# The end of the attention and the first unit of the shared FFN as one written sequence per engine

## Chip, cores and metric

The kernel runs on one core of a Trainium2 chip. The metric is device time in microseconds of one execution; the number given is the median of several runs. The two kernels compute the same function.

## The reference

One transformer block over `x` of shape (2, 1024, 512), in fp32. A modulation `silu(c) @ wmod` gives six vectors per batch. Then:

```
h   = layernorm(x) * (1 + ca) + sa
q,k = elu(rope(h Wq + bq)) + 1, elu(rope(h Wk + bk)) + 1          16 heads of 32
v,g = h Wv + bv, sigmoid(h Wg + bg)
per chunk of 64 tokens: S += k^T v;  Z += sum k;  o = g * (q S) / (q Z + 1e-6)
x   = x + ga * (o Wo + bo)
h   = layernorm(x) * (1 + cb) + sb
router: softmax(h Wr), 4 of 32 experts per token, at most 64 tokens an expert
shared = (silu(h Wsg) * (h Wsu)) Wsd * sigmoid(h Wse)             hidden size 1408
out = x + gb * (shared + sum over chosen experts of w * expert(h)) expert hidden size 352
```

## The kernel before

**Two blocks.** The program has two blocks, `attention` and `ffn`, with a border between them at which all engines meet. The end of the first also waits until its stores have landed. Inside a block every engine has its own hand-written order of work, and semaphores tie them. A matrix value that needs precision is split into a high part (ScalarE, a cast) and a low part (VectorE, a subtraction), and a product (`product`) makes three matmuls for each pair of 128-row pieces: a product over 512 inputs is 12 matmuls.

**Attention.** 16 tiles of 128 tokens, alternating between the two batches, pass through a software pipeline. `step(j, b)` is step number 2j + b, and `lag(j, b, d)` names the tile d steps back: in one step the engines do the projections of tile i (`k`, `v`, `q`, `g`), the states and the numerators of tile i - 1, the turn of the output and the `o` projection of tile i - 2, the second layer norm of i - 2, and the turn of its result (`h2T`), the router and the stores of i - 3. `real` leaves out what has no tile. Tiles end with step (7, 1), so steps (8, 0), (8, 1) and (9, 0) hold less and less work. `run_steps` writes the steps for each engine; the last ones stand outside the loop, and `begin_ffn(0)`, `(1)`, `(2)` stand after steps (8, 0), (8, 1), (9, 0).

**Shared FFN.** The hidden 1408 are 11 chunks of 128, in groups of three; the 16 tiles are four sets of four. A unit is one group on one set: for each chunk a gate and an up product (12 matmuls each, 512 tokens wide), the middle product (`Silu` and cast on ScalarE, multiplication and low part on VectorE), then four down products, one per tile, which VectorE evacuates into `acc` (L1277). Unit u + 1 may overwrite the banks only after these evacuations. The weights of a chunk come as a gate/up load (512 KB) and a down load (256 KB) into one raw buffer in `rows`, are split, and land in `area`, where the projection weights of the attention lay. `begin_ffn` loads and splits the first of them and TensorE makes gate and up of chunk 0 ahead of the last step; the other five products of unit 0 run in the FFN block.

**Unit 0 in the FFN block.** SP issues the tables, the expert weights of the first pair (`load_gate_up(0)`, four loads of 704 KB, L1053), the down load of chunk 2 (L140, after the down split of chunk 1), `gb`, and the next pair's weights. ScalarE issues the next tokens (L143). VectorE, in its written order: middle of chunk 0, split of chunk 2, softmax of the router (L1319 to L1325), down split of chunk 1, middle of chunk 1, the 8 largest (L1329), down split of chunk 2 (L161), middle of chunk 2, their indices (L1334), two evacuations, masks (L1345 to L1350), two evacuations, weights. From unit 3 on the experts' work is woven between the products.

Names of the trace: `rows` the raw buffer, `area` the weights, `psum` all banks, `h_both` the result of the second layer norm (L695), `proj` L664 the start of the residual, `state` L585 the running state. L99 is the matmul of `product` for every use.

Of the kernel before, what the change touches and what calls it, by code (L numbers as in the profile page):

```python
# [9 lines left out]
F32 = mybir.dt.float32  # L10
# [8 lines left out]
P = 128  # L19
# [45 lines left out]
STATIC_TAIL = [(7, 0), (7, 1), (8, 0)]  # L65


def run_steps(eng, step, prepare=lambda part: None, begin_ffn=lambda part: None):

    prepare(0)
    step(-1, 0)
    step(-1, 1)
    prepare(1)
    step(0, 0)
    prepare(2)
    step(0, 1)
    prepare(3)  # L80
    step(1, 0)
    step(1, 1)
    with eng.Fori(*LOOP_J) as j:
        step(j, 0)
        step(j, 1)
    for j, b in STATIC_TAIL:
        step(j, b)
    begin_ffn(0)
    step(8, 1)
    begin_ffn(1)  # L90
    step(9, 0)
    begin_ffn(2)
# [10 lines left out]
class SharedFFN:  # L103
# [5 lines left out]
    def __init__(self, nc, io, scr, area, rows, psum, sem):  # L109
# [3 lines left out]
        self.ws = [cut(c * cols, cols).rearrange("p (s n) -> p s n", s=2) for c in range(GROUP)]  # L113
        self.hT = [self.token_view(cut(GROUP * cols, SUB * 2 * D)), None]
        used = GROUP * cols + SUB * 2 * D
        self.guT = [cut(used + c * 2 * D, 2 * D).rearrange("p (s t) -> p s t", s=2) for c in range(GROUP)]
        self.ws_raw, self.gu = rows[:, 0:3 * D], rows[:, 3 * D:4 * D]
# [8 lines left out]
        self.gate_mm, self.up_mm = sem("gate_mm"), sem("up_mm")  # L126

# [31 lines left out]
    def down_low(self, dve, n, c):  # L159
        dve.wait_ge(self.wdn_hi, n + 1)  # L160
        self.nc.vector.tensor_tensor(self.ws[c][:, 1, self.down_w], self.ws_raw[:, self.down_w],  # L161
                                     raw(self.ws[c][:, 0, self.down_w]), ALU.subtract).then_inc(self.wdn_lo, 1)

# [9 lines left out]
def attention(nc, io, scr):  # L173

    with ExitStack() as ctx:
# [34 lines left out]
        xhat = sb("xhat", [P, D])  # L210
# [94 lines left out]
        with nc.Block() as block:  # L305
            @block.sync
            def _(sp):
# [28 lines left out]

                def step(j, b):
                    if real(j, b, -2):
                        jn, bn = lag(j, b, -2)
                        wait_tile(sp, xhat_done, j, b, 0)  # L340
                        sp.dma_start(xin[bn], x_t[bn, jn]).then_inc(x_in[bn], 16)
                    if real(j, b, 3):
                        jl, bl = lag(j, b, 3)
                        wait_tile(sp, x2_done, j, b, 3)
                        sp.sem_inc(waited_sp, 1)
                        sp.dma_start(x2_tiles[bl, jl], x2[bl][:]).then_inc(x2_out[bl], 16)
                        wait_tile(sp, h2_done, j, b, 3)
                        sp.dma_start(scr["h2"][bl, jl][:, 0:D], h2[bl]).then_inc(h2_out[bl], 16)
                    if real(j, b, 1):
                        jl, bl = lag(j, b, 1)  # L350
                        wait_tile(sp, x2_done, j, b, 3)
                        sp.dma_start(xres[bl][:], x_t[bl, jl]).then_inc(xres_in[bl], 16)
                    if real(j, b, 3):
                        jl, bl = lag(j, b, 3)
                        wait_tile(sp, h2T_lo, j, b, 3)
                        sp.dma_start(scr["h2T"][bl, jl], raw(h2T[:]).rearrange("p s c t -> p (s c t)"))\
                          .then_inc(h2T_out, 16)

                def begin_ffn(part):
                    if part == 0:  # L360
                        sp.wait_ge(g_mm, NT)
                        sp.wait_ge(h2T_out, 16 * B * SUB)
                        shared.load_gu(sp, 0)
                        shared.load_tokens(sp, 0)
                    elif part == 1:
                        shared.load_gu(sp, 1)
                        shared.load_down(sp, 0)
                    else:
                        shared.load_gu(sp, 2)
                        shared.load_down(sp, 1)  # L370

                run_steps(sp, step, prepare, begin_ffn)
# [7 lines left out]
            def _(pool):  # L380
# [27 lines left out]

                def step(j, b):
# [4 lines left out]
                    if real(j, b, 2):  # L414
                        jl, bl = lag(j, b, 2)
                        pool.wait_ge(xres_in[bl], 16 * (jl + 1))
                        pool.tensor_tensor(xres[bl][:], xres[bl][:], mod["gabo"][:, bl, :], ALU.add)\
                            .then_inc(xg_done, 1)
                    if real(j, b, 1):
                        block_diagonal(j, b, 1)  # L420
                    if real(j, b, -2):
                        jn, bn = lag(j, b, -2)
                        wait_tile(pool, mv1_done, j, b, -2)
                        pool.sem_inc(waited_pool, 1)
                        pool.tensor_scalar(rs1[bn][:, 0:1], mv1[bn][:, 1:2], LN_EPS, None, ALU.add).then_inc(rs1_a, 1)
                        wait_tile(pool, rs1_a, j, b, -2)
                        pool.tensor_tensor(rs1[bn][:, 1:2], rs1[bn][:, 0:1], minus_half[:], ALU.pow)\
                            .then_inc(rs1_done, 1)
                    if real(j, b, 0):
                        sine(j, b, "q")  # L430
                    if real(j, b, 2):
                        jl, bl = lag(j, b, 2)
                        wait_tile(pool, mv2_done, j, b, 2)
                        pool.sem_inc(waited_pool, 1)
                        pool.tensor_scalar(rs2[bl][:, 0:1], mv2[bl][:, 1:2], LN_EPS, None, ALU.add).then_inc(rs2_a, 1)
                        wait_tile(pool, rs2_a, j, b, 2)
                        pool.tensor_tensor(rs2[bl][:, 1:2], rs2[bl][:, 0:1], minus_half[:], ALU.pow)\
                            .then_inc(rs2_done, 1)

                run_steps(pool, step)  # L440

            @block.scalar
            def _(act):
# [19 lines left out]

                def step(j, b):
                    if real(j, b, 3):
                        jl, bl = lag(j, b, 3)
                        wait_tile(act, h2T_mm, j, b, 3)
                        if real(j, b, 4):
                            act.wait_ge(h2T_out, 16 * (2 * j + b - 3))
                            wait_tile(act, r_mm, j, b, 4)  # L470
                        nc.scalar.copy(h2T[:, 0], bank[2][:].rearrange("p (c t) -> p c t", c=KC)).then_inc(h2T_hi, 1)
                    if real(j, b, 0):
                        exponential(j, b, "k")
                    if real(j, b, 2):
                        wait_tile(act, oT_mm, j, b, 2)
                        wait_tile(act, o_mm, j, b, 3)
                        nc.scalar.copy(oT[:, 0], bank[3][:].rearrange("p (c t) -> p c t", c=KC)).then_inc(oT_hi, 1)
                    if real(j, b, 1):
                        wait_tile(act, qT_mm, j, b, 1)
                        wait_tile(act, n_mm, j, b, 2)  # L480
                        nc.scalar.copy(qT[:], bank[3][:].rearrange("p (g t) -> p g t", g=NG)).then_inc(qT_done, 1)
                    if real(j, b, 0):
                        exponential(j, b, "q")
                    if real(j, b, -1):
                        jn, bn = lag(j, b, -1)
                        wait_tile(act, hT_mm, j, b, -1)
                        wait_tile(act, g_mm, j, b, 1)
                        nc.scalar.copy(hT[bn][:, 0], bank[0][:].rearrange("p (c t) -> p c t", c=KC)).then_inc(hT_hi, 1)
                    if real(j, b, 0):
                        wait_tile(act, g_out, j, b)  # L490
                        nc.scalar.activation(th[b][:], th[b][:], ACT.Tanh, scale=0.5).then_inc(tanh_done, 1)

                def begin_ffn(part):
                    if part < 2:
                        shared.gu_high(act, part, part)
                    else:
                        shared.down_high(act, 0, 0)

                run_steps(act, step, prepare, begin_ffn)

            @block.vector
            def _(dve):
# [95 lines left out]

                def step(j, b):
                    if real(j, b, 0):  # L600
                        wait_tile(dve, k_mm, j, b)
                        wait_tile(dve, feat_done["k"], j, b, 1)
                        nc.vector.tensor_tensor(y[:, D:2 * D], bank[0][:], bias_k[:], ALU.add).then_inc(k_out, 1)  # L603
                    if real(j, b, 0):
# [3 lines left out]
                    if real(j, b, 3):  # L608
                        jl, bl = lag(j, b, 3)
                        wait_tile(dve, h2T_hi, j, b, 3)  # L610
                        nc.vector.tensor_tensor(h2T[:, 1], bank[2][:].rearrange("p (c t) -> p c t", c=KC),
                                                raw(h2T[:, 0]), ALU.subtract).then_inc(h2T_lo, 1)
                    if real(j, b, 0):
                        rotated(j, b, "k")
                    if real(j, b, 0):
                        features(j, b, "k")
                    if real(j, b, 0):
                        wait_tile(dve, v_mm, j, b)
                        wait_tile(dve, s_mm, j, b, 2, 2)
# [1041 lines left out]
```

## Time and profile before

| what | value |
|---|---|
| runs | 957.54, 957.53, 956.47 us; median 957.53 |
| profiled execution | 954.27 us, span 952.5 us |
| granted TensorE clock, mean | 0.973 |
| TensorE busy | 871.3 us (91%) |
| VectorE busy | 531.1 us (56%) |
| ScalarE, GpSimd busy | 202.0 us, 229.8 us |
| TensorE in the chain that ended last | 48% of the span |

Times in the rows count from the start of the span. A releaser behind `<-` is what ended the idle time. `PEclk` is the granted clock in parts of 2.4 GHz, so 0.50 is 1.2 GHz. The slices are 23.8 us long. The FFN block begins at 428.9 us.

### The profile page before, as it was taken

The page shows a single profiled execution, that of the slowest core. Times are in us where ns is not written, and L with a number is a line of the kernel's source. Part 1 is how long each engine was busy: PE and PEld are TensorE (multiplying, and loading weights), DVE is VectorE, ACT ScalarE, POOL GpSimd, SP SyncE. Part 2 cuts the span into 40 slices and gives each one's busy share as a digit, 9 for nine tenths or more (in the row PEclk, how much of TensorE's full clock was granted, in tenths as well). Part 3 has the DMA queues.
Part 4 walks back from the last instruction along what each step waited for, and adds up shares of the span by engine and source line. Part 5 has one row for each costly group of instructions (what it writes and reads, how often), then busy time and mean ns, then how long its engine had stood idle before and what let it go on. Part 6 is the DMA issues. An engine that isn't in the chain of part 4 may idle for free.

```text
span 952.5 us, 12133 instructions
## 1 busy us (share of the span) xinstructions
PE 871.3 (91%) x4415; PEld 635.7 (67%) x4416; DVE 531.1 (56%) x893; ACT 202.0 (21%) x349; POOL 229.8 (24%) x221
## 2 busy tenths in 40 slices
PE   3578799999999999777999999999999999999996
PEld 1256677777777778656777576667576666666674
DVE  3867888898989887655662233122233222233357
ACT  2221222222222222214111222211222111121110
POOL 0112444443443444310001222221120221121110
PEclk9789999999999999878999999999999999999999
DMA  9800222111222111439327877786786885882574
GB/s 310 287 16 1 88 88 81 66 66 66 77 66 86 68 77 57 177 119 389 137 89 215 288 253 275 246 276 248 252 271 243 294 301 176 301 279 71 179 251 177
DMA packets 65132, 166.83 MB, mean 175 GB/s; under 512 B 12352, under 2 KB 12992, under 8 KB 64448
## 3 DMA queue, kind: packets, MB, share of 16 engines
q1 hardware_dynamic: 51328, 121.94, 36.4%
q10 hardware_dynamic: 8640, 31.46, 8.9%
q0 software_dynamic: 5120, 12.85, 5.7%
q8 instruction: 28, 0.46, 0.2%
q14 instruction: 16, 0.13, 0.0%
HBM read 140.25 MB, written 25.97 MB: 175 GB/s over the span
## 4 chain that ended last, share of the span: by engine, by line
PE 48%; DVE 4%; ACT 1%; issue 1%; DMA 1%; ACTq 0%; DVEq 0%
PE psum L99 34%; PE psum L1538 8%; PE psum L1558 5%; PE psum L1524 1%; DVE acc L1295 1%; DMA rows<-in_ws 1%; PE psum L1546 1%; DVE rows L1264 0%; ACT area L1170 0%; DVE area L1269 0%; DVE acc L1289 0%; DVE acc L1281 0%; DVE top_i L1334 0%; DVE wx_dn L1345 0%; DVE acc L1277 0%
## 5 line engine op out<-in xcount | busy, mean ns | idle before, releaser
L99 PE MATMUL psum<-area 128*128 128x512 f32 x1056 | 257.2, 399 | 9.3 <-DVE area L1269 7.4
L99 PEld LDWEIGHTS psum<-area 128*128 128x128 f32 x1056 | 197.8, 191 | 65.0 <-issue 24.4
L99 PE MATMUL psum<-area,hT 128*128 128x512 f32 x768 | 196.8, 405 | 16.5 <-DVE hT L683 15.6
L99 PEld LDWEIGHTS psum<-area,hT 128*128 128x128 f32 x768 | 141.1, 190 | 51.7 <-DVE hT L683 18.8
L99 PE MATMUL psum<-tokens,area 128*128 128x512 f32 x528 | 127.6, 395 | 1.2 <-DVE acc L1277 1.2
L1137 POOL DMA_INDIRECT x_scratch<-ye,row_of_slot x32 | 45.8, 1430 | 312.8 <-DVE ye L1311 219.0
L99 PEld LDWEIGHTS psum<-tokens,area 128*128 128x128 f32 x528 | 97.4, 188 | 25.9 <-issue 6.5
L1264 DVE TENSOR_TENSOR rows<-sil,psum 128x512 f32<-128x512 f32 x44 | 30.2, 687 | 132.5 <-PE psum L99 126.2
L1538 PE MATMUL psum<-wx_gu,xs 128*64 128x352 f32 x512 | 79.3, 462 | 0.0
L404 POOL TENSOR_TENSOR scratch<-scratch,sin_t 128x512 f32<-128x512 f32 x32 | 50.5, 1578 | 97.7 <-DVE scratch L603 95.9
L1538 PEld LDWEIGHTS psum<-wx_gu,xs 128*64 128x64 f32 x512 | 35.3, 137 | 39.7 <-issue 39.7
L1281 DVE SCALAR_TENSOR_TENSOR acc<-psum,sig,acc 128x512 f32<-128x512 f32 x48 | 35.6, 749 | 46.8 <-PE psum L99 46.8
L1163 ACT ACTIVATE sil<-psum 128x512 f32<-128x512 f32 x44 | 26.3, 598 | 137.2 <-PE psum L99 137.2
L1170 ACT CAST area<-rows 128x512 fp32r<-128x512 f32 x44 | 27.2, 619 | 124.5 <-DVE rows L1264 124.5
L396 POOL TENSOR_TENSOR blocks<-state,group_mask 128x528 f32<-128x528 f32 x32 | 42.2, 1318 | 42.2 <-DVE state L585 42.2
L460 ACT ACTIVATE scratch<-scratch 128x512 f32<-128x512 f32 x32 | 20.2, 631 | 135.9 <-DVE scratch L574 135.9
L1269 DVE TENSOR_TENSOR area<-rows,area 128x512 fp32r<-128x512 f32 x44 | 30.5, 693 | 30.2 <-ACT area L1170 30.2
L750 PE MATMUL psum<-scratch,c_silu 128*128 128x512 f32 x48 | 25.2, 678 | 23.9 <-DMA scratch<-in_wmod 23.9
L1303 DVE TENSOR_TENSOR xgu<-xg,psum 128x352 f32<-128x352 f32 x16 | 8.3, 522 | 69.5 <-ACT xg L1187 69.5
L99 PE MATMUL psum<-wo_hi,oT 128*128 128x512 f32 x128 | 46.1, 422 | 0.0
L1558 PE MATMUL psum<-wx_dn,xguT 128*64 128x512 f32 (+1 forms) x192 | 44.8, 601 | 0.0
L574 DVE TENSOR_TENSOR scratch<-scratch 128x512 f32<-128x512 f32 x32 | 36.6, 1145 | 5.0 <-POOL scratch L404 5.0
(146 smaller groups left out, 1009.5 us busy)
## 6 DMA issues: line engine op xcount, KB each, us to landing
wx_gu<-in_wg_x SPq DMA_DIRECT2D x32, 704.0 KB, 7.3
wx_gu<-in_wu_x SPq DMA_DIRECT2D x32, 704.0 KB, 9.4
wx_dn<-in_wd_x SPq DMA_DIRECT2D x32, 512.0 KB, 5.2
tokens<-h2T_scratch ACTq DMA_DIRECT2D x6, 2048.0 KB, 10.0
area<-h2T_scratch ACTq DMA_DIRECT2D x6, 2048.0 KB, 9.9
h2T_scratch<-h2T SPq DMA_DIRECT2D x16, 512.0 KB, 2.9
scratch<-in_wmod SPq DMA_DIRECT2D x6, 1024.0 KB, 5.6
wx_dn<-in_wd_x SPq DMA_DIRECT2D x32, 192.0 KB, 6.0
```

Source lines behind the costliest of these rows:

```text
L99: last = nc.tensor.matmul(out, l, r, start=start and n == 0, stop=stop and n == len(passes) - 1)
L396: pool.tensor_tensor(blocks[:, :, groups, :], state[bl][:, :, groups, :], group_mask[:].unsqueeze(1).unsqueeze(1).broadcast_to((P, 2, 2, SW)),
L404: pool.tensor_tensor(t2[:, qk[n]].rearrange("p (h e) -> p h e", e=DK), y[:, qk[n]].rearrange("p (h e) -> p h e", e=DK), sin_t[:, j, :].uns ...
L574: nc.vector.tensor_tensor(pairs(y), pairs(t1), pairs(t2)[:, :, ::-1], ALU.add)\
L1137: pool.indirect_dma_start(x2_rows, bass.IndirectOffsetOnAxis(row_of_slot[:, e:e + 1], 0), ye[h * CAP:(h + 1) * CAP, :], None, compute_op=A ...
L1163: nc.scalar.activation(sil[:], pair[c][0][:], ACT.Silu).then_inc(sil_done, 1)
L1170: nc.scalar.copy(guT[c][:, 0], gu).then_inc(gu_hi, 1)
L1264: v.tensor_tensor(gu, sil[:], pair[c][1][:], ALU.mult).then_inc(gu_done, 1)
L1269: v.tensor_tensor(guT[c][:, 1], gu, raw(guT[c][:, 0]), ALU.subtract).then_inc(gu_lo, 1)
L1281: v.scalar_tensor_tensor(acc[:, i], down_bank(u, r)[:], sig[:, i:i + 1], acc[:, i], ALU.mult, ALU.add)\
L1538: last = nc.tensor.matmul(ps[half, 0:F], xs[:, c, half], wx_gu[:, p % 2, h, n * XGU + c * F:n * XGU + (c + 1) * F], start=c == 0, stop=c = ...
L1558: last = nc.tensor.matmul(psY[half, :], xguT[0:k, c, half], wx_dn[0:k, h, c * D:(c + 1) * D], start=c == 0, stop=c == FX - 1)
```

## The change

Each engine gets a function `tail` that writes out, in one order, what steps (8, 0), (8, 1), (9, 0) held and most of unit 0 of the shared FFN. The bodies of `step` become named functions with the same instructions (`h2T_turn`, `residual`, `norm2` and so on), so that `tail` can call them. In it are gate 0, up 0, gate 1, up 1 and gate 2, the middle products of chunks 0 and 1, all gate/up splits and the down splits of chunks 0 and 1. Some turns use another psum bank. In the FFN block unit 0 keeps up 2, the middle of chunk 2, its down split and the down products; SP's order there is the same.

The gate/up load of chunk 0 is issued in step (7, 1), the tokens and the down load of chunk 0 right after it. For this the weights of chunk 0 lie over the `k` projection, the tokens over `k` and `v`, chunk 1 over `v` and `q`, chunk 2 over `q` and `g`. `xhat` is gone: norm1 writes `h_buf` in both of its steps. Its 2 KB per partition serve `sil`, which both blocks now use. The loads of chunk 3 are issued in unit 0.

```diff
-        self.ws = [cut(c * cols, cols).rearrange("p (s n) -> p s n", s=2) for c in range(GROUP)]
-        self.hT = [self.token_view(cut(GROUP * cols, SUB * 2 * D)), None]
+        tokens = SUB * 2 * D
+        at = lambda c: c * cols + (tokens if c else 0)
+        self.ws = [cut(at(c), cols).rearrange("p (s n) -> p s n", s=2) for c in range(GROUP)]
+        self.hT = [self.token_view(cut(cols, tokens)), None]
+        used = GROUP * cols + tokens
...
 # norm1 (VectorE); xhat, a tile of its own, is gone
-            wait_tile(dve, h_done, j, b, -1)
-            nc.vector.scalar_tensor_tensor(xhat[:], xin[bn], mv1[bn][:, 0:1], mod["ca1"][:, bn, :],
+        wait_tile(dve, hT_mm, j, b, 0)
+        nc.vector.scalar_tensor_tensor(h_buf[bn], xin[bn], mv1[bn][:, 0:1], mod["ca1"][:, bn, :],
...
 # SP
+        if last_step(j, b):
+            sp.wait_ge(xhat_done, NT)
+            shared.load_gu(sp, 0)
...
+    def tail():
+        sp.wait_ge(v_mm, NT)
+        sp.wait_ge(h2T_out, 16 * B * SUB)
+        shared.load_tokens(sp, 0)
+        sp.wait_ge(hT_mm, NT)
+        shared.load_down(sp, 0)
+        store_x2(8, 0)
+        shared.load_gu(sp, 1)
+        load_xres(8, 0)
+        store_h2(8, 0)
+        shared.load_gu(sp, 2)
+        store_h2T(8, 0)
+        shared.load_down(sp, 1)
+        store_x2(8, 1)
+        store_h2(8, 1)
+        store_x2(9, 0)
+        store_h2T(8, 1)
+        store_h2(9, 0)
+        store_h2T(9, 0)
...
 # GpSimd
+    def tail():
+        block_diagonal(8, 0, 0)
+        block_diagonal(8, 0, 1)
+        scaled_bias(8, 0)
+        scaled_bias(8, 1)
+        root2(8, 0)
+        root2(8, 1)
...
 # ScalarE
+        if last_step(j, b):
+            act.wait_ge(k_mm, NT)
+            shared.gu_high(act, 0, 0)
...
+    def tail():
+        act.wait_ge(qT_mm, NT)
+        qT_copy(8, 0, bank[1])
+        oT_high(8, 0)
+        h2T_high(8, 0, bank[2])
+        shared.down_high(act, 0, 0)
+        act.wait_ge(q_mm, NT)
+        shared.gu_high(act, 1, 1)
+        shared.gate_silu(act, 0, 0)
+        oT_high(8, 1)
+        h2T_high(8, 1, bank[3])
+        act.wait_ge(g_mm, NT)
+        shared.mid_high(act, 0, 0)
+        shared.gu_high(act, 2, 2)
+        shared.gate_silu(act, 1, 1)
+        h2T_high(9, 0, bank[3])
+        shared.mid_high(act, 1, 1)
+        shared.down_high(act, 1, 1)
...
 # VectorE
+        if last_step(j, b):
+            shared.gu_low(dve, 0, 0)
...
+    def tail():
+        running_state(8, 0, 0)
+        running_state(8, 0, 1)
+        oT_low(8, 0)
+        h2T_low(8, 0, bank[2])
+        shared.down_low(dve, 0, 0)
+        shared.gu_low(dve, 1, 1)
+        output(8, 0)
+        residual(8, 0)
+        oT_low(8, 1)
+        norm2(8, 0)
+        shared.mid_mult(dve, 0, 0)
+        logits_copy(8, 0)
+        shared.mid_low(dve, 0, 0)
+        residual(8, 1)
+        h2T_low(8, 1, bank[3])
+        shared.gu_low(dve, 2, 2)
+        norm2(8, 1)
+        logits_copy(8, 1)
+        shared.mid_mult(dve, 1, 1)
+        h2T_low(9, 0, bank[3])
+        shared.mid_low(dve, 1, 1)
+        shared.down_low(dve, 1, 1)
+        logits_copy(9, 0)
...
 # TensorE
+    def tail():
+        def gate_up(which, c):
+            pe.wait_ge(shared.wgu_lo, c + 1)
+            shared.multiply(which, c)
+
+        chunk_states(8, 0, 0)
+        chunk_states(8, 0, 1)
+        pe.wait_ge(shared.hT_in[0], 16)
+        pe.wait_ge(q_out, NT)
+        gate_up(0, 0)
+        pe.wait_ge(g_out, NT)
+        qT_turn(8, 0, bank[1])
+        oT_turn(8, 0)
+        h2T_turn(8, 0, bank[2])
+        numerators(8, 0)
+        pe.wait_ge(h2T_lo, NT - 2)
+        o_project(8, 0)
+        gate_up(1, 0)
+        oT_turn(8, 1)
+        router(8, 0)
+        pe.wait_ge(proj_done, NT - 1)
+        o_project(8, 1)
+        pe.wait_ge(oT_lo, NT)
+        h2T_turn(8, 1, bank[3])
+        pe.wait_ge(state_done, 4 * NT)
+        gate_up(0, 1)
+        router(8, 1)
+        gate_up(1, 1)
+        h2T_turn(9, 0, bank[3])
+        pe.wait_ge(shared.sil_done, 1)
+        gate_up(0, 2)
+        router(9, 0)
...
-        return [("gate", 1), ("up", 1), ("gate", 2), ("up", 2), ("down", 0), ("down", 1), ("down", 2), ("down", 3)]
+        return [("up", 2), ("down", 0), ("down", 1), ("down", 2), ("down", 3)]
...
 # ScalarE, FFN
     load_next_tokens(0)
-    gate(0, 0)
-    up(0, 0)
-    shared.gu_high(act, 2, 2)
+    gate(0, 2)
+    up(0, 2)
+    shared.load_gu(act, GROUP)
+    shared.down_high(act, 2, 2)
+    shared.load_down(act, GROUP)
     act.wait_ge(r_sub, 1)
     nc.scalar.activation(prob, prob, ACT.Exp).then_inc(r_exp, 1)
     nc.scalar.activation(sig[:], logits[:, :, E], ACT.Sigmoid).then_inc(r_sig, 1)
-    shared.down_high(act, 1, 1)
-
-    for u in range(ALL_UNITS):
-        if u:
-            load_next_tokens(u)
+
+    for u in range(1, ALL_UNITS):
...
 # VectorE, FFN
-    mult(0, 0)
-    low(0, 0)
-    shared.gu_low(dve, 2, 2)
-    softmax()
-    shared.down_low(dve, 1, 1)
-    mult(0, 1)
-    low(0, 1)
-    largest()
-    shared.down_low(dve, 2, 2)
     mult(0, 2)
     low(0, 2)
+    shared.down_low(dve, 2, 2)
+    softmax()
+    largest()
     indices()
     down(0, 0)
```

## Rows read from the trace of the kernel before

**Rows 1.** The page: busy share of TensorE in 40 equal slices, in tenths.
```profile
PE   3578799999999999777999999999999999999996
```

**Rows 2.** Busy time by stretch: each engine's us and instructions, PEclk, DMA, GB/s.
```profile
460.00:500.00 40.00, 39.47 (x204) 31.89 (x204) 21.45 (x33) 5.55 (x10) 0.00 (x0) 1.00 0.25 80
```

**Rows 3.** Waits of TensorE from 460 us on: total us, times, longest.
```profile
PE psum L99 <- DVE area L1269: 2.7, 3, 1.3
```

**Rows 4.** TensorE in order of time: start us, us, operation, [idle before, releaser].
```profile
392.67 0.91 PE L776 MATMUL psum<-v,scratch 64*128 64x132 f32 x8 [2.45 <-DVE state L585]
...
407.60 1.13 PE L737 MATMUL psum<-ident,h_both 128*128 128x128 f32 x4 [4.85 <-DVE h_both L695]
...
418.02 5.62 PE L99 MATMUL psum<-area 128*128 128x512 f32 x24
...
425.51 0.28 PE L99 MATMUL psum<-wr_hi,h2T 128*128 128x34 f32 x1 [1.40 <-DVE h2T L611]
...
428.93 13.56 PE L99 MATMUL psum<-area 128*128 128x512 f32 x48 [1.91 <-PEq L305]
...
450.25 7.31 PE L99 MATMUL psum<-area 128*128 128x512 f32 x24 [4.08 <-DVE area L1269]
458.76 2.99 PE L99 MATMUL psum<-tokens,area 128*128 128x512 f32 x12 [1.20 <-DVE acc L1277]
```

**Rows 5.** Busy time in stretches of 2 us, columns as in rows 2.
```profile
394.00:396.00 2.00, 2.00 (x12) 2.00 (x11) 1.16 (x3) 0.59 (x1) 2.00 (x2) 0.50 0.99 313
...
398.00:400.00 2.00, 2.00 (x6) 1.52 (x6) 0.00 (x0) 1.53 (x2) 0.00 (x0) 0.53 0.96 387
...
424.00:426.00 2.00, 0.60 (x6) 0.49 (x5) 0.93 (x2) 1.10 (x2) 0.00 (x0) 1.00 0.32 126
...
430.00:432.00 2.00, 2.00 (x6) 1.58 (x5) 0.63 (x1) 1.26 (x2) 0.00 (x0) 0.50 0.85 272
...
440.00:442.00 2.00, 2.00 (x11) 1.65 (x10) 0.69 (x1) 1.18 (x3) 0.00 (x0) 1.00 1.03 422
```

**Rows 6.** VectorE in order of time, 400 to 460 us.
```profile
401.73 0.69 DVE L664 TENSOR_TENSOR proj<-psum,mod_ga 128x512 f32<-128x512 f32 x1 [4.49 <-PE psum L99]
...
405.87 1.68 DVE L695 SCALAR_TENSOR_TENSOR h_both<-proj,rs,mod_sb 128x512 f32<-128x512 f32 x1 [0.83 <-POOL rs L437]
...
409.16 1.22 DVE L156 TENSOR_TENSOR area<-rows,area 128x1024 fp32r<-128x1024 f32 x1
...
434.83 0.68 DVE L1319 TENSOR_REDUCE small<-logits 128x16 f32<-128x512 f32 x1
...
447.44 0.69 DVE L161 TENSOR_TENSOR area<-rows,area 128x512 fp32r<-128x512 f32 x1 [2.91 <-ACT area L152]
...
452.73 1.41 DVE L1277 TENSOR_SCALAR acc<-psum,sig 128x512 f32<-128x512 f32 x2
...
454.27 2.50 DVE L1345 TENSOR_TENSOR wx_dn<-idx_f,tables 128x512 bf16<-128x512 f32 x4
...
457.87 1.40 DVE L1277 TENSOR_SCALAR acc<-psum,sig 128x512 f32<-128x512 f32 x2
```

**Rows 7.** ScalarE in order of time, 430 to 450 us.
```profile
433.68 1.28 ACT L1209 ACT_TABLE_LOAD   x1
...
446.72 0.62 ACT L152 CAST area<-rows 128x512 fp32r<-128x512 f32 x1 [4.42 <-DMA rows<-in_ws]
```

**Rows 8.** Issues of SP; then landing times of `wx_gu`, `rows`, `tokens` (issued 428.89).
```profile
430.69 1.53 SPq L1053 DMA_DIRECT2D wx_gu<-in_wu_x  x1
439.79 0.33 SPq L140 DMA_DIRECT2D rows<-in_ws  x1
...
DMA to landing us min/median/max: 8.3/11.4/15.4
...
DMA to landing us min/median/max: 3.2/4.6/6.9
...
DMA to landing us min/median/max: 15.1/15.1/15.1
```

More of the change, by code:

```diff
@@ L64, with last_step, run_steps @@
 LOOP_J = (2, 7)
-STATIC_TAIL = [(7, 0), (7, 1), (8, 0)]
-def run_steps(eng, step, prepare=lambda part: None, begin_ffn=lambda part: None):
+LAST = (7, 1)
+def last_step(j, b):
+    return isinstance(j, int) and (j, b) == LAST
+def run_steps(eng, step, tail, prepare=lambda part: None):
     prepare(0)
@@ L85, in run_steps @@
         step(j, 1)
[L86 to L92, printed above, removed]
+    step(7, 0)
+    step(*LAST)
+    tail()
 def product(nc, out, pairs, start=True, stop=True):
@@ L352, in step @@
-                        sp.dma_start(xres[bl][:], x_t[bl, jl]).then_inc(xres_in[bl], 16)
+                        load_xres(j, b)
                     if real(j, b, 3):
[L354 to L370, printed above, removed]
@@ L373, in _ @@
+                run_steps(sp, step, tail, prepare)
                 sp.wait_ge(gb_out, 32)
@@ L484, in step @@
                     if real(j, b, -1):
[L485 to L488, printed above, removed]
+                        hT_high(j, b)
                     if real(j, b, 0):
[L490 to L499, printed above, removed]
+                        tanh(j, b)
+                def tail():
[16 more added lines that the diff above has]
+                    shared.down_high(act, 1, 1)
+                run_steps(act, step, tail, prepare)
             @block.vector
@@ L723, in begin_ffn @@
-                def begin_ffn(part):
-                    if part < 2:
-                        shared.gu_low(dve, part, part)
-                    else:
-                        shared.down_low(dve, 0, 0)
-                run_steps(dve, step, prepare, begin_ffn)
+                        output(j, b)
+                def tail():
[22 more added lines that the diff above has]
+                    logits_copy(9, 0)
@@ L731, in _ @@
+                run_steps(dve, step, tail, prepare)
             @block.tensor
@@ new lines, in oT_turn, with router @@
+                def oT_turn(j, b):
+                    wait_tile(pe, o_done, j, b, 2)
+                    wait_tile(pe, qT_done, j, b, 2)
+                    transpose_tile(bank[3][:], o_buf).then_inc(oT_mm, 1)
+                def router(j, b):
+                    wait_tile(pe, h2T_lo, j, b, 3)
+                    wait_tile(pe, logits_done, j, b, 4)
+                    wait_tile(pe, o_done, j, b, 2)
+                    product(nc, psN[:, 1, 300:300 + RW],
+                            [((h2T[:, 0, c], h2T[:, 1, c]), (wr_hi[:, c], wr_lo[:, c])) for c in range(KC)])\
+                        .then_inc(r_mm, 1)
@@ new lines, in q_project, with qT_turn @@
+                def q_project(j, b):
+                    wait_tile(pe, k_out, j, b)
+                    project("q", bank[0][:], hT[b]).then_inc(q_mm, 1)
+                def qT_turn(j, b, into=bank[3]):
+                    jl, bl = lag(j, b, 1)
+                    wait_tile(pe, feat_done["q"], j, b, 1)
+                    for g in range(NG):
+                        last = nc.tensor.transpose(into[:, g * P:(g + 1) * P], feat[bl][:, g * P:(g + 1) * P],
+                                                   ident[:])
+                    last.then_inc(qT_mm, 1)
@@ new lines, in o_project, with hT_turn @@
+                def o_project(j, b):
+                    wait_tile(pe, oT_lo, j, b, 2)
+                    if not real(j, b, 3):
+                        pe.wait_ge(mod_ready, copies_before["gb"] + 4)
+                    project("o", bank[2][:], oT).then_inc(o_mm, 1)
+                def hT_turn(j, b):
+                    jn, bn = lag(j, b, -1)
+                    wait_tile(pe, h_done, j, b, -1)
+                    wait_tile(pe, q_out, j, b)
+                    transpose_tile(bank[0][:], h_buf[bn]).then_inc(hT_mm, 1)
@@ new lines, in g_project, with numerators @@
+                def g_project(j, b):
+                    wait_tile(pe, v_out, j, b)
+                    project("g", bank[1][:], hT[b]).then_inc(g_mm, 1)
+                def numerators(j, b):
+                    jl, bl = lag(j, b, 1)
+                    wait_tile(pe, qT_done, j, b, 1)
+                    wait_tile(pe, o_done, j, b, 2)
+                    wait_tile(pe, blocks_done, j, b, 1, 2, 2)
+                    for g in range(NG):
+                        for c in range(2):
+                            last = nc.tensor.matmul(psN[c * CS:(c + 1) * CS, g // 2, (g % 2) * SW:(g % 2 + 1) * SW],
+                                                    qT[:, g, c * CS:(c + 1) * CS], blocks[:, c, g, :],
+                                                    start=True, stop=True)
+                    last.then_inc(n_mm, 1)
@@ L797, in step @@
                     if real(j, b, 2):
[L798 to L800 removed]
+                        oT_turn(j, b)
                     if real(j, b, 3):
[L802 to L807 removed]
+                        router(j, b)
@@ L859 @@
+                run_steps(pe, step, tail, prepare)
 FCH = FS // P
```

474 lines of the change are left out of this document (247 added, 227 removed).

## The prediction

> **What bounds the kernel now.** I read the page first. TensorE is busy 9 tenths or more in most slices, with dips only at the start, in the stretch from about 388 to 460 us, and at the end [rows 1]. The table of stretches says the same: from 460 to 500 us TensorE is busy 39.47 of 40 us, at the full clock [rows 2], and the waits of TensorE after 460 us come to 2.7 us in all [rows 3]. So whatever the change does to the moment at which the second unit of the shared FFN starts (458.76 us, its first product [rows 4]) reaches the end one for one. The edit lies between 368 and 458.76 us, and I only have to find where that start goes.
>
> In TensorE's order of time [rows 4] the stretch has waits of 2.45 us (a VectorE result), 4.85 (VectorE, the second layer norm), 1.40, 1.91 (the border between the two blocks of the program), 4.08 and 1.20. After the longer ones the granted clock is at the lower level, 1.2 GHz: 0.50 at 394 to 396 and at 430 to 432, after idle times of 2.45 and 1.91 us; after the 1.40 it stayed at 1.00 [rows 4, 5]. A product of 12 matmuls takes 2.8 us at the full clock (5.62 for 24 [rows 4]) and about 5.1 at half (6 matmuls in each 2 us of 430 to 434, as [rows 5] counts them, with overlap).
>
> What ends last ahead of 458.76? Walk back on VectorE: the third evacuation of unit 0 at 457.87, behind the masks (454.27), two evacuations (452.73) and the search for indices, which began after `low(0, 2)`; that chain began with the low half of the third chunk's down weights at 447.44, which waited 2.91 us for ScalarE [rows 6], which had waited 4.42 us for the DMA until 446.72 [rows 7]. That load was issued at 439.79 and took 6.9 us; the last of the four 704 KB expert loads, issued at 430.69, took 15.4, so it landed at 446.1, and the small one, issued 9 us later, 0.6 us behind it [rows 8]. So unit 1 starts 458.76 - 446.72 = 12.0 us after this landing, and the landing is 446.72 - 428.89 = 17.8 us after the FFN block begins (call that moment T0; TensorE's first instruction there is at 428.93 [rows 4]). Now: T0 + 17.8 + 12.0.
>
> **Part 1, the new layout of the weights, and norm1.** Same bytes and same operations; the order `ws0, tokens, ws1, ws2` only lets the loads start earlier. norm1 writes `h_buf` at once instead of `xhat`: same count and size, and the wait for `hT_mm` that moves ahead was met a step earlier. Zero for steps before (7, 1). If that cover were gone, it would cost one VectorE operation of some 0.7 us per step, 16 times; nothing points to it.
>
> **Part 2, the tail (TensorE 388 us to T0).** The loads of chunk 0 and of the tokens now start near 370 and 375.5 us and are in by 386; they lie beside full TensorE work. `gu_low(0)` (1.22 us, the first row of that form in [rows 6]) goes ahead of the output of tile 14 on VectorE and delays it and the running state of tile 15 by 1.1. I followed the written order with the durations of the trace; each time is worked out:
> - running state of tile 15, first half, ready at 393.6 (392.5 now, plus 1.1). TensorE has idled since 388.7, 5 us, so it comes back at half clock: states to 394.6, gate of chunk 0 to 399.7 (5.1), three turns to 401.7, numerators to 402.8.
> - o of tile 14 waits for `h2T_low` of tile 13 on VectorE (403.2), ends 406.15; up of chunk 0 409.0; turn of tile 15 409.5; router 13 410.85; o of tile 15 413.8; turn of tile 14's h2 414.3; gate of chunk 1 417.15.
> - VectorE meanwhile: down low, gu_low(1) to 405.2, output to 406.95, residual 14 to 409.45 (2.5 us, its first row at 401.73 and the end of its aggregate before 404.3 [rows 6]), low half, norm2 to 412.3 (GpSimd's root in it, 405.87 is its row [rows 6]), first middle product to 412.95. Then `mid_low(0)` waits for ScalarE until 415.55, because `mid_high(0)` stands behind the copy of tile 14's turn; residual 15 could have begun at 413.8 and begins at 416.2. It ends 418.7, and `h2T_low(14)` 419.3.
> - router 14 waits for that: TensorE is idle 417.15 to 419.35, 2.2 us. Then router 1.35, up of chunk 1 2.85, turn .5, gate of chunk 2 2.85, router 1.35: 428.3 at full clock, and T0 some 0.7 us later, 429.0. If the 2.2 us bring the lower clock (1.91 did, 1.40 did not), this comes up to 3.1 us later, 432.0.
> So T0 is 429.0 to 432.0 against 428.89. I take 430.9, +2.0, as 2.2 is nearer to the row that fell but my gap is good only to 1 us. In return five of the six gate and up products are done ahead of T0 (now two). The gain is real work moved, and the question is who was waiting for it.
>
> **Part 3, unit 0 after T0.** SP's order there is untouched: tables, four expert loads (2.8 MB), then the down weights of chunk 2. The wait that held this last load back to 439.79 is gone, it issues at T0 + 3.4, but it still stands behind 2.8 MB on its queue, beside 2 MB of tokens on ScalarE's queue (15.1 us [rows 8]). In the trace loads of this queue land in the order of issue. I take T0 + 16.8: 1.0 less than now, since the third gate/up load and a down load are no longer in flight at T0; bounds 14.5 (5.3 MB at the 422 GB/s of 440 to 442 [rows 5], plus 1.9) and 18.5.
> The Trainium skill, "DMA: Bandwidth & Descriptors", section "Queues, rings and completion order", says that each DMA engine consumes a ring in order and takes turns between the rings of different issuers. The order of landing agrees. By that rule the added 512 KB load of chunk 3 on ScalarE's queue would also be served ahead of it, 1.2 us by the same rate, and I would have said T0 + 18.0.
>
> What is behind the landing is now longer. `down_low(2)` was moved ahead of `softmax()` and `largest()` on VectorE, and VectorE executes in order. From landing: high half and low half 1.4 (446.72 to 448.13), softmax 3.8 (434.83 to 438.64), ScalarE's table load (1.28 us [rows 7]), of which 0.35 is not covered, largest 1.6, indices 2.7 (450.02 to 452.7), two evacuations 1.35, masks 3.8 (454.05 to 457.87), third evacuation and hand over 0.9 [rows 4, 6, 7]: 15.9, against 12.0 now. Now the softmax and the maxima lie beside the DMA wait; after, `low(0, 2)` does, which is 2 us of work. +3.9, bounds +3 and +4.5.
>
> TensorE is early in unit 0: up of chunk 2 and 12 down matmuls end at T0 + 5.8, the other 24 (7.31 us for them [rows 4], up to 8.9) by landing + 10.3. It then idles 5 us until unit 1 instead of 1.20, so unit 1 begins at half clock. Slow stretches with TensorE busy went from 428.93 to about 434 and from 392.67 to about 400 (0.53 in 398 to 400 [rows 4, 5]); half of them is lost: 2.6 and 3.6, or nothing if the clock holds. I take 2.5. The three weight loads of chunk 3 issued early cost nothing else: they are wanted four units later.
>
> **Sum.** +2.0 (T0), -1.0 (landing), +3.9 (chain), +2.5 (clock) = +7.4 us. Against the profiled execution (954.27 us, span 952.5) 961.7; the median of the runs is 3.3 higher, 957.53, so 964.9.
>
> **Rivals.**
> A. The down weights land early (faster). If the small load passes the expert loads, it needs 3.4 + 3.2 (the landing of its like at 427.88, the least in [rows 8]) = T0 + 6.6. Unit 1 then starts at T0 + 22.5; with T0 429.0 at best 451.5, -7.3, and +2.5 for the clock: -4.8, 952.7. It turns to a gain when the landing is earlier than about T0 + 9. For: its issue is 5.6 us earlier than before, counted from T0. Against: landing in order of issue, every time I looked. 0.13.
> B. The tail is shorter than I have it (still slower, less). With no lower clock in the tail and a tighter chain T0 could be 426.5: -2.4 - 1.0 + 3.9 + 2.5 = +3.0, 960.5. For: up to 9 us of idle TensorE are in that stretch now. Against: the new order holds the critical turns behind a gate product. 0.2.
> C. Nothing measurable: terms cancel (T0 -2.4, landing at the lower bound -3.3, chain +3.9, clock +2): 957.7. 0.07.
> My forecast, with its own range 959 to 969 (all four terms between their bounds): 0.6.
> That the five products do not run ahead of T0 is no rival: their inputs are there.
>
> **Numbers.** What a measurement of this kernel can tell from no change is about 0.2%, 1.9 us. Faster: A, 0.13. Same: C and the low end of B, 0.09. Slower: 0.78. The range goes from 954.5 (much of A left out) to 969.5 (T0 at 432, landing at T0 + 18.5, clock 3.6: +12 leaves a little out above).
>
> **What would show it.** TensorE idle near 389 to 393.6 and half clock in the gate product after it; an idle time near 2 us ahead of router 14; T0 at 429 to 432; the third down load landing 15 to 18 us after T0, with VectorE idle until then and the softmax behind it; TensorE idle over 4 us ahead of unit 1 and a clock of 0.5 there; from unit 1 to the end the same duration as now but for the clock. Wrong if the load lands within 9 us of T0, if VectorE's softmax begins before it, or if T0 comes before 425.

## The result, and the profile after

The changed kernel takes 961.93 us in the median of eight runs (960.37 to 964.59), the kernel before on the same chip 957.67: a ratio of 1.0046 (95% interval 1.0034 to 1.0059), 4.3 us slower. The forecast was slower by 7.4, 964.9. The profiled execution took 961.83 us, near its median, with a span of 959.7; that of before (954.27) lay 3.3 us under its own median, so the two spans differ by 7.2 us and not by 4.3. Part of that is ahead of anything the change touches: the last `k` projection starts at 368.33 before and at 370.62 after.

The page's slices of TensorE and of its clock, to be held against [rows 1]:

```profile
PE   3579799999999999784799999999999999999996
...
PEclk9789999999999999897899999999999999999999
```

The dip moved: one slice now stands at 4 (about 432 to 456 us). TensorE in order of time, the lines that answer to [rows 4]:

```profile
396.09 1.25 PE L932 MATMUL psum<-v,scratch 64*128 64x132 f32 x8 [5.07 <-DVE state L686]
397.27 4.12 PE L100 MATMUL psum<-area 128*128 128x512 f32 x12
...
420.59 0.28 PE L100 MATMUL psum<-wr_hi,h2T 128*128 128x34 f32 x1 [2.15 <-DVE h2T L708]
...
430.00 5.68 PE L100 MATMUL psum<-area 128*128 128x512 f32 x24 [0.56 <-PEq L332]
449.33 8.04 PE L100 MATMUL psum<-area 128*128 128x512 f32 x24 [13.65 <-DVE area L166]
463.74 4.95 PE L100 MATMUL psum<-tokens,area 128*128 128x512 f32 x12 [6.38 <-DVE acc L1470]
```

The FFN block starts at 429.96 us (T0, SP's first issue). TensorE does `up` of chunk 2 and 12 down matmuls, then stands still for 13.65 us for the low half of the down weights, does the other 24, and stands still again, 6.38 us, for VectorE's evacuation. Then unit 1's first product takes 4.95 us instead of 2.99, at a granted clock of 0.50 (columns as in rows 2):

```profile
464.00:466.00 2.00, 2.00 (x5) 1.53 (x5) 1.32 (x4) 0.00 (x0) 0.00 (x0) 0.50 0.00 0
```

The chain that ended last says why all of this is late, read backwards from the product at 463.74 (start us, us, what):

```profile
431.78 0.53 SPq L1265
432.31 0.04 issue
432.36 15.55 DMA rows<-in_ws
447.93 0.63 ACT area L157
448.58 0.70 DVE area L166
...
449.68 1.28 ACT L1417
...
451.02 0.59 ACT wx_dn L1417
451.64 0.70 DVE small L1516
...
453.37 1.60 DVE wx_dn L1522 x16
455.00 2.69 DVE top_i L1527 x18
457.71 1.41 DVE acc L1470 x2
...
459.25 2.51 DVE wx_dn L1538 x4
...
462.94 0.67 DVE acc L1470
463.61 0.14 issue
463.74 4.95 PE psum L100 x12
```

Two links carry it: the 256 KB load of chunk 2's down weights, 15.55 us from issue to landing, and behind it on VectorE everything from the low half to the third evacuation, with the softmax (L1516) and the maxima (L1522), which before lay beside that load. VectorE's own line shows the wait, 13.52 us (start us, us, [idle before, releaser]):

```profile
448.58 0.69 DVE L166 TENSOR_TENSOR area<-rows,area 128x512 fp32r<-128x512 f32 x1 [13.52 <-ACT area L157]
449.19 0.68 DVE L1512 TENSOR_REDUCE small<-logits 128x16 f32<-128x512 f32 x1
```

From unit 1 on nothing new waits; TensorE's waits after 470 us are 3.0 us (2.7 in [rows 3]):

```profile
PE psum L100 <- DVE area L189: 3.0, 3, 1.4
```

To separate the stretches I use five numbers from each trace: the last `k` projection to T0; T0 to the landing (the start of ScalarE's high half, which waits for it); landing to the first product of unit 1; how long that product takes; and from its start to the end of the span. All in us; each is a difference of two starts of rows, or a row's duration.

| kernel | k to T0 | T0 to landing | landing to unit 1 | first product | unit 1 to end |
|---|---|---|---|---|---|
| before | 60.56 | 17.83 | 12.04 | 2.99 | 493.74 |
| before, second profile | 60.60 | 17.17 | 12.05 | 4.54 | 495.29 |
| after | 59.34 | 17.97 | 15.81 | 4.95 | 495.96 |
| e1 VectorE's order undone | 59.20 | 17.75 | 10.07 | 2.99 | 493.94 |
| e2 down load first on SP | 62.13 | 7.37 | 15.82 | 5.04 | 496.09 |
| e3 filler on TensorE | 62.14 | 17.71 | 15.82 | 2.97 | 493.93 |
| e4 chunk 3's loads late | 59.16 | 16.70 | 15.47 | 5.46 | 496.55 |
| e5 swap in the tail | 58.55 | 17.79 | 15.82 | 5.11 | 496.06 |
| e6 several together | 58.24 | 7.44 | 9.28 | 36 matmuls 10.04 | 495.58 |
| e8 before, softmax late | 60.68 | 17.30 | 17.68 | 2.98 | 493.64 |

After against before: -1.2, +0.1, +3.8, and +2.2 in the last column: +4.9 us in the two profiles, +4.3 in the medians.

### The profile page after: what moved, and what is told of

Same layout as the page of the kernel before. It is cut to its first block, busy times and chain, and to the rows that moved or that the text cites. A ratio compares the mean times of both kernels' runs of the same rounds, so it can differ in the third digit from the quotient of the medians.

```text
span 959.7 us, 12135 instructions
## 1 busy us (share of the span) xinstructions
PE 869.2 (91%) x4416; PEld 633.8 (66%) x4416; DVE 529.4 (55%) x893; ACT 201.8 (21%) x349; POOL 230.3 (24%) x221
## 4 chain that ended last, share of the span: by engine, by line
PE 48%; DVE 3%; DMA 2%; issue 1%; ACT 1%; SPq 0%; ACTq 0%; DVEq 0%
PE psum L100 34%; PE psum L1725 8%; PE psum L1745 5%; DMA rows<-in_ws 2%; PE psum L1711 1%; DVE acc L1488 1%; PE psum L1733 1%; DVE rows L185 0%; ACT area L177 0%; DVE acc L1482 0%; DVE acc L1474 0%; DVE top_i L1527 0%; DVE wx_dn L1538 0%; DVE area L189 0%; DVE acc L1470 0%
## 5 line engine op out<-in xcount | busy, mean ns | idle before, releaser
L100 PE MATMUL psum<-area,hT 128*128 128x512 f32 x768 | 199.0, 408 | 14.9 <-DVE hT L775 13.9
```

Source lines behind the costliest of these rows:

```text
L100: last = nc.tensor.matmul(out, l, r, start=start and n == 0, stop=stop and n == len(passes) - 1)
```

## The experiments

Times are medians of runs beside the kernel before on the same chip; ratios are to that kernel with their 95% intervals. e1 to e4 shared one chip (before: 957.84), e5 to e8 another (957.21). "Against the changed kernel" compares ratios, which leaves about 1.5 to 2 us of uncertainty.

**e1, VectorE's order undone.**

```diff
                 low(0, 2)
-                shared.down_low(dve, 2, 2)
                 softmax()
                 largest()
+                shared.down_low(dve, 2, 2)
                 indices()
```

(On ScalarE the exp and the sigmoid go ahead of `down_high(2, 2)` in the same way; the down load of chunk 3 stays behind it.)

> The changed kernel with one thing undone: VectorE does the softmax and the 8 largest before the low half of chunk 2's down weights (ScalarE its exp and sigmoid before the high half), as before the change. Theory (the chain behind the landing got longer): the landing stays near T0 + 18.0 us, but behind it stand only 10.1 us (1.4 high and low half, 2.7 indices, 1.35, 3.8, 0.9) instead of 15.8: -5.7 us for unit 1, and TensorE idles about 1 us ahead of it instead of 6.4, so its first gate product takes 3.0 instead of 4.95: another -2. In all -7 to -8 against the changed kernel, 954.5, which is 3 us under the kernel before. Rival (TensorE's late down products or the tail set the start of unit 1): within 1 us of the changed kernel.

Measured 955.62 us, ratio 0.9983 (0.9969 to 0.9997): 2.2 faster than before and 6.0 less than the changed kernel by ratio (1.0046 - 0.9983), where I had expected 7 to 8. TensorE at unit 1:

```profile
458.06 2.99 PE L100 MATMUL psum<-tokens,area 128*128 128x512 f32 x12 [0.43 <-DVE acc L1470]
```

The chain behind the landing is 10.07 us, as counted (10.1); the idle time is 0.43 and the product is at the full clock. The rival falls. From T0 to the end this trace is 8.0 us shorter than that of the changed kernel; why the medians give 2 less is open, and most of it is within their uncertainty. This kernel also prices the rest of the change: the tail and the other moves are worth 2.2 us against the kernel before (0.3 to 3.0 by the interval of the ratio). So the reordering of unit 0 cost some 6 us and the rest gave about 2.

**e8, the same move alone in the kernel before.**

```diff
                 shared.gu_low(dve, 2, 2)
-                softmax()
                 shared.down_low(dve, 1, 1)
                 mult(0, 1)
                 low(0, 1)
-                largest()
                 shared.down_low(dve, 2, 2)
+                softmax()
+                largest()
```

> The kernel before with one thing of the change done alone: in unit 0 of the FFN block VectorE does the softmax and the 8 largest behind the low half of chunk 2's down weights, with ScalarE's exp and sigmoid behind its high half. Theory (work moved behind the landing is added to the path): landing stays at T0 + 17.8, behind it 12.0 + 4.2 + 1.6 = 17.8 us, unit 1 at T0 + 35.6 instead of 29.9, and its first product at the half clock costs another 2: 965 in all. Rival (that chain is not what sets unit 1): within 1 us of the kernel before.

Measured 962.19 us, ratio 1.0053 (1.0041 to 1.0066): +5.0. Landing to unit 1 is 17.68 (expected 17.8), the first product is not slow:

```profile
457.55 8.60 PE L99 MATMUL psum<-area 128*128 128x512 f32 x24 [10.13 <-DVE area L1269]
466.06 2.98 PE L99 MATMUL psum<-tokens,area 128*128 128x512 f32 x12
```

Here TensorE's last 24 down matmuls end just as VectorE is ready, so there is no idle time ahead of unit 1 and no lower clock: the 2 us I added for it were wrong, the chain was right. (TensorE had waited 10.13 us ahead of those 24, which took 8.60 us instead of some 5.6; that loss lies beside VectorE's chain, whose third evacuation ends at 465.91, so it delays unit 1 by little or nothing.) The order of these few operations, changed in a kernel with none of the rest, gives the loss.

**e2, the down load ahead of the expert loads on SP.**

```diff
                 sp.dma_start(tables[:], io["tables"]).then_inc(table_in, 16)
-                load_gate_up(0)
                 shared.load_down(sp, 2)
+                load_gate_up(0)
```

> The changed kernel with SP issuing the down weights of chunk 2 ahead of the four expert loads instead of behind them. Theory (loads of one queue land in order of issue, and this landing opens VectorE's chain): landing at T0 + 4 to 6 us instead of 18.0, unit 1 at T0 + 20 to 22 instead of 33.8, so -12 to -13 us against the changed kernel, 949; TensorE still idles some 8 us ahead of unit 1 and starts it at the half clock. Rival (landing is set by the total traffic, whatever the order): landing at T0 + 14 or later and less than 3 us gained. Second rival (something else, such as the expert weights or the tables, then is late): landing early but less than 8 us gained.

Measured 953.43 us, ratio 0.9952 (0.9935 to 0.9970): 4.4 faster than before, 9 less than the changed kernel where I expected 12 to 13. ScalarE's line, landing ahead of it:

```profile
439.79 0.62 ACT L157 CAST area<-rows 128x512 fp32r<-128x512 f32 x1 [2.96 <-DMA rows<-in_ws]
```

T0 is 432.42, so the landing is at T0 + 7.37, not + 17.97: the place in the queue sets most of it, and the rival of the total traffic falls. It is later than my 4 to 6, and that is most of what the gain falls short by; that the 2 MB of tokens on ScalarE's queue share the DMA engines with it is the likely reason, and no run tests it. From T0 to the end the trace is 10.5 us shorter than after; the gap to the 9 of the medians is inside their uncertainty.

**e4, chunk 3's loads late.**

```diff
                 up(0, 2)
-                shared.load_gu(act, GROUP)
                 shared.down_high(act, 2, 2)
-                shared.load_down(act, GROUP)
```

(Both are issued after `up(1, 0)`, as before the change.)

> The changed kernel with the two weight loads of chunk 3 issued by ScalarE in unit 1, as before the change, instead of in unit 0. Theory (the 512 KB load on ScalarE's queue shares the DMA engines with the load that is waited for): landing of chunk 2's down weights at T0 + 16.8 instead of 18.0, total -1.2 us. Rival (the order inside SP's queue alone sets it): landing and time unchanged, within 0.4 us.

Measured 962.47 us, ratio 1.0051 (1.0031 to 1.0071): no difference from the changed kernel that these runs can tell. The landing did move:

```profile
447.68 0.62 ACT L157 CAST area<-rows 128x512 fp32r<-128x512 f32 x1 [12.28 <-DMA rows<-in_ws]
```

T0 is 430.98, so T0 + 16.70 instead of + 17.97. The three other traces that have this order on SP and the 512 KB on the other queue land at + 17.71 to + 17.79 (e1, e3, e5), so those 512 KB cost 1.0 to 1.3 us. Of the 1.6 us that unit 1 came earlier, counted from T0, its slower first product (5.46) took back 0.5; from T0 to the end this trace is 1.0 us shorter, which the medians can't confirm.

**e3, filler on TensorE.** Nothing of the computation is changed; the results of the filler are not used.

```diff
                 for u in range(ALL_UNITS):
+                    if u == 1:
+                        for _ in range(22):
+                            nc.tensor.matmul(psT, guT[0][:, 0, 0:P], ws[0][:, 0, down_w], start=True, stop=True)
```

> The changed kernel with 22 matmuls (512 columns, results unused, an idle bank) after unit 0's down products on TensorE: they fill about 5.2 of the 6.4 us in which it waits for VectorE ahead of unit 1. Theory (the lower clock at the start of unit 1 costs the end 2.2 us): the first gate product takes 3.0 us instead of 4.95, clock 1.00 there, total -2 us, 960. Rival (the lower clock is absorbed by later waits): same time as the changed kernel.

Measured 960.63 us, ratio 1.0029 (1.0013 to 1.0044), 1.6 less than the changed kernel.

```profile
451.95 8.16 PE L100 MATMUL psum<-area 128*128 128x512 f32 x24 [13.38 <-DVE area L166]
459.94 5.15 PE L1752 MATMUL psum<-area 128*128 128x512 f32 x22
466.37 2.97 PE L100 MATMUL psum<-tokens,area 128*128 128x512 f32 x12 [1.28 <-DVE acc L1470]
```

The product is back at 2.97 and the stretch from unit 1 to the end at 493.93, 2.0 under the changed kernel's: useless work on an idle engine shortened what follows. The 1.6 us of the medians agree, but are inside their uncertainty and would not show it by themselves; what does is the last column of the table, in which every trace with unit 1's first product at the full clock has 493.6 to 493.9 us and every other one 495.3 or more. So the term of the clock is not absorbed later.

**e5, swap in the tail.**

```diff
                     oT_high(8, 1)
-                    h2T_high(8, 1, bank[3])
                     act.wait_ge(g_mm, NT)
                     shared.mid_high(act, 0, 0)
+                    h2T_high(8, 1, bank[3])
```

> The changed kernel with two ScalarE operations of the tail swapped: the high half of chunk 0's middle product goes ahead of the copy of tile 14's turn. Theory (VectorE's residual of tile 15 is late because its written order puts it behind a low half that waits for ScalarE; that residual makes TensorE wait 2 us ahead of router 14, and in some executions the clock falls there): the residual begins at 415.5 instead of 417.45 us of the trace, TensorE's wait ahead of router 14 shrinks under 0.5 us, T0 comes 1.7 to 2 us earlier, and never with the lower clock behind that wait; total -2 to -3, 959.4. Rival (TensorE's own products set T0): T0 and time within 0.5 us.

Measured 959.54 us, ratio 1.0028 (1.0018 to 1.0037): 1.7 less than the changed kernel, a little under the 2 to 3 that was expected, and about as much as the uncertainty. The trace shows the mechanism. TensorE has no idle time left ahead of router 14, and VectorE's residual follows the low half at once:

```profile
415.62 0.69 DVE L189 TENSOR_TENSOR area<-rows,area 128x512 fp32r<-128x512 f32 x1 [0.64 <-ACT area L177]
416.23 0.68 DVE L757 TENSOR_TENSOR proj<-psum,mod_ga 128x512 f32<-128x512 f32 x1
```

It starts 3.25 us after the first matmul of tile 15's `o` (412.98), in the changed kernel 5.30 (417.45 - 412.15). k to T0 is 58.55, 0.8 less than in the changed kernel, though the first gate product of this execution took 5.43 us and that of the changed one 4.12; the two traces without the swap that have such a slow first gate product (e2, e3) have 62.13 and 62.14.

**e7, the kernel before again.**

> The kernel before, unchanged, for a second profile. Theory: the head of the program (modulation loads, up to about 48 us) differs by 1 to 2 us between executions, while the stretch from the last k projection to T0 (60.6 us) and from T0 to unit 1 (29.9 us) repeats within 0.5. Rival: these two stretches vary as much, and the comparison of two profiles misleads.

One run, 959.04 us. The last `k` projection started at 371.89 us, 3.6 us later than in the first profile, so the head varies by even more than I said. k to T0 is 60.60 against 60.56; T0 to unit 1 29.22 against 29.87, a little beyond the 0.5 (the landing). And unit 1:

```profile
461.71 4.54 PE L99 MATMUL psum<-tokens,area 128*128 128x512 f32 x12 [2.80 <-DVE acc L1277]
```

VectorE was no later than in the first profile; TensorE's 24 down matmuls took 5.72 us here instead of 7.31, so it waited 2.80 us instead of 1.20, and its clock fell. So the kernel before also pays for unit 1's clock in one of its two profiled executions.

**e6, several together.** e2's order on SP, e5's swap, and:

```diff
                 largest()
+                for r in range(SUB):
+                    down(0, r)
                 indices()
-                down(0, 0)
-                down(0, 1)
                 masks()
-                down(0, 2)
-                down(0, 3)
                 weights()
```

(TensorE's `positions` moves from behind gate 0 of unit 1 to behind gate 1.)

> The changed kernel with the down weights of chunk 2 issued ahead of the expert loads, the swap in the tail, and in unit 0 the four evacuations ahead of the indices and masks (TensorE's positions one gate product later in unit 1). Theory: landing at T0 + 7.4 as measured, behind it 1.4 + 4.2 + 1.6 + three evacuations 2.1 = 9.3, so unit 1 at T0 + 17 (33.8 in the changed kernel, 23.2 with the SP order alone); T0 itself 2 earlier: -6 and -2 against the run with the SP order alone (953.4), and about 1 us for less idle time ahead of unit 1: 944.5. Rival (the masks and positions then hold TensorE inside unit 1): unit 1 early, but a wait of TensorE of several us behind gate 1 and less than half the gain.

Measured 941.47 us, ratio 0.9838 (0.9822 to 0.9855): 15.7 faster than before, some 20 under the changed kernel, and 3 more than forecast. Against e2 the ratios differ by 10.9 us, where I had counted 9: in the traces the stretch from k to T0 is 3.9 us shorter and not 2 (62.13 to 58.24), because e2's execution had fallen to the lower clock in the tail.

```profile
427.14 5.68 PE L100 MATMUL psum<-area 128*128 128x512 f32 x24 [0.56 <-PEq L332]
435.93 5.73 PE L100 MATMUL psum<-area 128*128 128x512 f32 x24 [3.11 <-DVE area L166]
443.82 10.04 PE L100 MATMUL psum<-tokens,area 128*128 128x512 f32 x36 [2.16 <-DVE acc L1470]
453.93 1.80 PE L1688 MATMUL psum<-wx_dn 128*128 128x480 bf16 x15
```

Landing at T0 + 7.44, unit 1 at T0 + 16.72 (forecast 17), and no wait behind gate 1, so the rival falls. It still pays for unit 1's clock behind the wait of 2.16 us: the first 36 matmuls take 10.04 us, the 36 from 455.58 on 8.43. Of the versions measured this is the one to keep: the tail that the change wrote is good once the load and the evacuations behind it are ordered by who waits for them.

## Why the prediction was right in direction and too large

The forecast was 7.4 us slower, 964.9, with a range of 959 to 969; measured are 4.3 and 961.93. The profiled execution was forecast at 961.7 and took 961.83, and that is luck: 2.3 us of it lie ahead of the last `k` projection, where the change does nothing. Part of the median's closeness is luck too: the tail came out 3.2 us under my term and the landing 1.1 over it.

- **What bounds the kernel, and that unit 1's start goes to the end one for one: right.** The last column of the table is 493.6 to 493.9 us where the first product ran at the full clock and 495.3 to 496.6 where it did not, while the start itself moved between 443.82 and 466.37 us.
- **The tail (T0): missed.** The step said 429.0 to 432.0, +2.0 against before; measured in the same frame it is -1.2. The idle time ahead of router 14 was foreseen at 2.2 us and is 2.15. What failed is the next term, "2.2 is nearer to the row that fell", for which I had added 1.9 us: the clock held in this execution. Two more executions with the same tail held it too (e1 and e4, k to T0 59.20 and 59.16), and two lost it (e2 and e3, 62.13 and 62.14). These two are 2.9 us longer, but 1.3 of it is there before the wait, as their first gate product took 5.36 and 5.41 us instead of 3.97 to 4.16; behind the wait they lose 1.6, where I had priced up to 3.1. The other 1.3 us of the miss is that first gate product (429.0 against 427.7 in the frame of before): it took 4.12 us, not 5.1.
- **The row that I sorted the waits by: misread.** The prediction has "1.91 did, 1.40 did not" for the two waits ahead of T0. But in the kernel before TensorE works until 427.0, and the wait of 1.91 us has only just begun when the granted clock falls (0.70 in 427.0 to 427.5, 0.50 from 427.5 on):

```profile
426.00:428.00 2.00, 1.03 (x10) 0.93 (x9) 0.79 (x2) 0.00 (x0) 0.00 (x0) 0.80 0.83 281
```

What precedes the fall is the wait of 1.40 us and 1.5 us of small router matmuls, so this row does not show that 1.91 us bring the lower clock and 1.40 do not.
- **The landing: missed by 1.2 us.** I took T0 + 16.8, measured 17.97. The term left out was the 512 KB load on ScalarE's queue; e4 prices it at 1.0 to 1.3 us. The Trainium skill, "DMA: Bandwidth & Descriptors", section "Queues, rings and completion order", has each engine take turns between rings, and the 18.0 that followed from it agrees.
- **The chain behind the landing: right.** 15.9 forecast, 15.81 measured, 12.0 before; e1 and e8 undo and redo it alone.
- **The clock at unit 1: right in the profile (+2.2 of 2.5), probably too large in the median.** e3 shows that it costs 2.0 us. But I priced the kernel before at the full clock from one profile, an execution that kept it; e7 shows that it pays 1.6 us at times, how often is not known.
- **Together** the profiled terms are -1.2 + 0.1 + 3.8 + 2.2 = +4.9 instead of +7.4. Rival A fell with the landing (its mechanism is real only when SP's order is changed, as in e2). Rival B had T0 at 426.5 and 960.5: nearer in time than the forecast, with T0 4.4 us ahead of my 430.9; measured are 3.2, of which 1.9 is the clock term and 1.3 the first gate product. I had given it 0.2.

## What to carry to other kernels

When work is written out in one order per engine, a step that waits for a load should stand behind the work that does not need the load; moving the softmax and the maxima ahead of one `down_low` was worth 6 us, more than the 2 that the tail and the other moves gave. Read a load's landing by its place in the queue: 256 KB behind 2.8 MB took 15.6 us, and ahead of it 7. Where the engine that bounds the kernel idles as here (2.15 and 2.80 us) ahead of a long busy stretch, price the lower clock as a chance (it cost 1.6 to 2.2 us a time here), not as a yes or no, and take a second profile of the kernel before to see whether it already pays.

## What the runs showed of the hardware that I had not expected

The same idle time gives different clocks in different executions. In e1 and e2 TensorE waits 2.15 us at the same place in the same code (until 420.89 and 421.47); the granted clock in the next stretches (columns as in rows 2):

```profile
422.00:424.00 2.00, 2.00 (x12) 1.71 (x12) 1.48 (x3) 0.00 (x0) 0.39 (x1) 1.00 0.48 199
424.00:426.00 2.00, 2.00 (x12) 1.75 (x11) 0.69 (x1) 0.25 (x1) 0.00 (x0) 1.00 0.33 131
```

for e1, and for e2:

```profile
422.00:424.00 2.00, 2.00 (x11) 1.90 (x11) 1.97 (x4) 0.00 (x0) 0.98 (x1) 0.62 0.64 262
424.00:426.00 2.00, 2.00 (x6) 1.52 (x6) 0.10 (x1) 0.00 (x0) 0.00 (x0) 0.53 0.34 131
```

Full clock (2.4 GHz) in the one, 0.53, near the 1.2 GHz level, in the other. In e2 TensorE was busy again from 421.47 on, and the clock fell only after 422: the fall came behind the wait, in the middle of work.

The two executions were not alike before the wait, though. The first and the second gate product of the tail, e1 and then e2:

```profile
397.56 4.16 PE L100 MATMUL psum<-area 128*128 128x512 f32 x12
415.72 3.02 PE L100 MATMUL psum<-area 128*128 128x512 f32 x12
...
396.93 5.36 PE L100 MATMUL psum<-area 128*128 128x512 f32 x12
416.31 3.02 PE L100 MATMUL psum<-area 128*128 128x512 f32 x12
```

Counted from the last `k` projection (371.04 and 370.29) the second one starts 1.3 us later in e2, and T0 comes 2.9 us later. So 1.3 us go back to the first gate product, behind 5 us of idle time, and 1.6 to the wait ahead of router 14. All five traces with this tail go the same way: where the first gate product took 3.97 to 4.16 us the clock held at the second place (after, e1, e4), where it took 5.36 and 5.41 it fell (e2, e3). Five traces don't show why the two go together.

In all seven traces that have it that first product took 3.97 to 5.43 us. Such terms move single profiles of one kernel by up to 2.9 us, where the change moved its median by 4.3.
